# GpSimd adds the second chunk of exponentials to the first; TensorE sums two chunks instead of three

### What does this kernel compute?

```python
def reference(x, ctx, mask, Wq, Wk, Wv, Wo, w_gate_up, w_proj):
    def attention(query, key):                       # G = 4 groups, 4 heads each, dh = 32
        Q = (query @ Wq).reshape(b, q_len, G, Hpg, dh) / math.sqrt(dh)
        K = (key @ Wk).reshape(b, kv_len, G, dh)
        V = (key @ Wv).reshape(b, kv_len, G, dh)
        scores = jnp.einsum('bqghd,bkgd->bghqk', Q, K) + slopes * (k - q)
        scores = jnp.where(mask, scores, neg)
        w = jax.nn.softmax(scores, axis=-1)
        return jnp.einsum('bghqk,bkgd->bqghd', w, V).reshape(b, q_len, 512) @ Wo
    def ffn(x):
        gate, up = jnp.split(x @ ternary_quant(w_gate_up).T, 2, axis=-1)
        return rms_norm(jax.nn.silu(gate) * up) @ ternary_quant(w_proj).T
    x = x + attention(layernorm(x), ctx)
    return x + ffn(layernorm(x))
```

### Which lines change?

GpSimd gets four additions a batch, one for each group: the exponentials of chunk 1 are added to those of chunk 0 in place, after the weighted values of chunk 0 have been read. The sums of exponentials then accumulate over chunk 2 and the combined chunk; the sums over chunk 2 stay early in the next step, those over the combined chunk come two row-score pairs later, ahead of the keys. The counter `pvc_done` now follows the weighted values; `sums_done` follows the sums and `e_added` the additions.

```diff
                 o = o_t[:, :, b * S:(b + 1) * S]
                 pool.tensor_tensor(o, o, rec[:, :].rearrange("p (r n) -> p r n", r=R), ALU.mult).then_inc(o_done, 1)
 
+
+            def add_chunks(b):
+                pool.wait_ge(pvc_done, 3 * b + 1)
+                pool.wait_ge(exp_done, score_pairs(b, 1, 1))
+                for g in range(G):
+                    last = pool.tensor_tensor(e_v[:, 0, g, :], e_v[:, 0, g, :], e_v[:, 1, g, :], ALU.add)
+                last.then_inc(e_added, 1)
+
             def quantize_rest(n):
                 hat, w = w_hat[:, n % 2, :], w_sb[:, n * NCH:(n + 1) * NCH]
                 pool.wait_ge(hat_done, n + 1)
...
                 pool.tensor_tensor(rstd[:, t:t + 1], rstd[:, t:t + 1], half_pow[:, 0:1], ALU.pow).then_inc(rstd2_done, 1)
 
 
+            add_chunks(0)
             for b in range(1, B - 1):
                 pool.wait_ge(mx_read, row_pairs(b + 1, 1, 0))
                 quantize_rest(2 * b - 1)
                 weigh(b - 1)
-            for t in range(3):
-                invert_deviation(t)
+                if b == B - 2:
+                    invert_deviation(0)
+                    invert_deviation(1)
+                add_chunks(b)
+            invert_deviation(2)
             weigh(B - 2)
+            add_chunks(B - 1)
             invert_deviation(3)
             invert_deviation(4)
             weigh(B - 1)
...
             def exp(b, c, p, at):
                 act.wait_ge(sc_done, score_pairs(b, c, p))
                 if b and p == 0:
-                    act.wait_ge(pvc_done, 3 * (b - 1) + c + 1)
+                    if c == 0:
+                        act.wait_ge(sums_done, 2 * b)
+                    elif c == 1:
+                        act.wait_ge(e_added, b)
+                        act.wait_ge(pvc_done, 3 * b - 1)
+                    else:
+                        act.wait_ge(sums_done, 2 * b - 1)
                 act.activation(e_v[:, c, 2 * p:2 * p + 2, :], pair[at][0:KC, :, 0:RS], ACT.Exp).then_inc(exp_done, 1)
 
             def double_abs(n):
...
                 dve.tensor_copy(max_sb[:, :], bank[at][0:MROWS, 0:S // 2].bitcast(BF16)).then_inc(max_copied, 1)
 
             def invert(b):
-                dve.wait_ge(pvc_done, 3 * (b + 1))
+                dve.wait_ge(sums_done, 2 * (b + 1))
                 if b:
                     dve.wait_ge(o_done, b)
                 dve.reciprocal(rec[:, :], bank[DEN][:, 0:RS]).then_inc(rec_done, 1)
...
                         pe.wait_ge(q_copied, 2 * R)
                 for g in range(G):
                     to = slice(g * DH, (g + 1) * DH)
-                    pe.matmul(bank[PV][to, 0:RS], v_sb[0:KC, b % 3, c, to], e_v[:, c, g, :],
-                              start=(c == 0), stop=(c == NC - 1))
+                    last = pe.matmul(bank[PV][to, 0:RS], v_sb[0:KC, b % 3, c, to], e_v[:, c, g, :],
+                                     start=(c == 0), stop=(c == NC - 1))
+                last.then_inc(pvc_done, 1)
 
             def weight_sums(b, c):
-                if c == 0 and b:
+
+                if c == 2 and b:
                     pe.wait_ge(rec_done, b)
+                if c == 0:
+                    pe.wait_ge(e_added, b + 1)
                 for g in range(G):
                     to = slice(g * DH, (g + 1) * DH)
                     last = pe.matmul(bank[DEN][to, 0:RS], ones[0:KC, 0:DH], e_v[:, c, g, :],
-                                     start=(c == 0), stop=(c == NC - 1))
-                last.then_inc(pvc_done, 1)
+                                     start=(c == 2), stop=(c == 0))
+                last.then_inc(sums_done, 1)
 
             def group_means(n, at):
                 pe.wait_ge(abs_done, n + 1)
...
                 row_scores(nxt, 2, 1, B01)
 
                 if b:
+                    weight_sums(b - 1, 0)
                     pe.wait_ge(pv_copied, b)
                 else:
                     pe.wait_ge(q_copied, 5)
...
                     out_projection(2)
                     pe.wait_ge(x2_done, 2)
                 weighted_values(b, 0)
-                weight_sums(b, 0)
                 if more:
                     pe.wait_ge(mean_copied, 2 * b + 2)
                     row_scores(b + 2, 0, 0, B01)
                     pe.wait_ge(exp_done, score_pairs(b, 2, 0))
                     row_scores(b + 2, 0, 1, B23)
                 weighted_values(b, 1)
-                weight_sums(b, 1)
                 pe.wait_ge(exp_done, score_pairs(b, 2, 1))
                 turn_max(nxt, 7)
 
...
             weighted_values(last - 1, 2)
             weight_sums(last - 1, 2)
             out_projection(3)
+            weight_sums(last - 1, 0)
             pe.wait_ge(max_in[last % 2], max_uses(last))
             key_scores(last, 0, 0, B23)
             key_scores(last, 0, 1, B67)
...
             pe.wait_ge(exp_done, score_pairs(last, 0, 1))
             key_scores(last, 1, 1, B67)
             weighted_values(last, 0)
-            weight_sums(last, 0)
             pe.wait_ge(x2_lo, 2)
             turn_tokens(2)
             pe.wait_ge(exp_done, score_pairs(last, 1, 0))
...
             pe.wait_ge(exp_done, score_pairs(last, 1, 1))
             key_scores(last, 2, 1, B67)
             weighted_values(last, 1)
-            weight_sums(last, 1)
             pe.wait_ge(exp_done, score_pairs(last, 2, 0))
             group_means(14, B23)
             pe.wait_ge(exp_done, score_pairs(last, 2, 1))
             weighted_values(last, 2)
             weight_sums(last, 2)
+            weight_sums(last, 0)
             group_means(15, B67)
 
             def gate_up(n):
```

More of the change, by code:

```diff
@@ L179, in layer @@
             sem(n) for n in ("mx_done", "mx_read", "max_h", "max_split", "mt_done", "max_copied"))
-        sc_done, exp_done, pvc_done, pv_copied, rec_done, o_done = (
-            sem(n) for n in ("sc_done", "exp_done", "pvc_done", "pv_copied", "rec_done", "o_done"))
+        sc_done, exp_done, pvc_done, e_added, sums_done, pv_copied, rec_done, o_done = (
+            sem(n) for n in ("sc_done", "exp_done", "pvc_done", "e_added", "sums_done", "pv_copied", "rec_done", "o_done"))
         abs_done, mean_done, mean_copied, scale_done, mask_done, sign_done, signed, hat_done, rest_done, w_done = (
```

### What did one profiled run look like?

One profiled execution on the slowest core, in us unless ns is written; L12 is line 12 of the kernel. 1 busy time (PEld: TensorE's weight loads), 2 busy tenths in 40 slices (PEclk: granted clock), 3 DMA queues, 4 the chain that ended last, 5 costly groups with the idle time before them and its releaser, 6 DMA issues.

```text
span 384.7 us, 5825 instructions
## 1 busy us (share of the span) xinstructions
PE 367.4 (96%) x2286; PEld 179.4 (47%) x2304; DVE 275.6 (72%) x466; ACT 163.9 (43%) x240; POOL 50.2 (13%) x47
## 2 busy tenths in 40 slices
PE   8889999999999999999999998999999999899796
PEld 3545546353535353544343455565444444444242
DVE  2724545689898979798975579789978788799511
ACT  1321244364646454553517544357453445344100
POOL 0310200231314040505121100000010000100000
PEclk9999999999999999999999999999999999999999
DMA  8995399420202020000000000000000000000101
GB/s 300 288 178 112 100 201 200 129 82 3 80 2 80 2 82 1 2 2 1 2 1 2 1 2 2 0 2 0 2 1 0 2 0 3 0 28 27 56 27 55
DMA packets 8582, 19.77 MB, mean 51 GB/s; under 512 B 1727, under 2 KB 4159, under 8 KB 8299
## 3 DMA queue, kind: packets, MB, share of 16 engines
q1 hardware_dynamic: 4604, 12.52, 9.9%
q0 software_dynamic: 3152, 6.29, 9.1%
q10 hardware_dynamic: 799, 0.60, 0.8%
HBM read 23.78 MB, written 1.84 MB: 67 GB/s over the span
## 4 chain that ended last, share of the span: by engine, by line
PE 70%; issue 14%; DVE 8%; ACT 3%; DMA 3%; ACTq 0%; POOLq 0%; POOL 0%; DVEq 0%
PE pair L1010 14%; PE pair L811 6%; PE pair L732 6%; PE pair L759 6%; PE pair L1036 6%; PE pair L790 5%; PE pair L746 5%; PE pair L739 5%; PE pair L798 4%; PE pair L771 3%; DMA q_bias<-q_rows 3%; PE pair L755 3%; DVE wqo L667 2%; PE pair L805 2%; ACT e_sb L368 2%
## 5 line engine op out<-in xcount | busy, mean ns | idle before, releaser
L1010 PE MATMUL pair<-x2t,w_sb 128*128 128x384 f16 (+1 forms) x512 | 99.6, 352 | 0.0
L505 DVE TENSOR_REDUCE row_max<-pair 112x2 f32<-112x750 f32 x64 | 57.7, 934 | 30.3 <-PE pair L759 30.3
L1010 PEld LDWEIGHTS pair<-x2t,w_sb 128*128 128x128 bf16 x512 | 50.0, 98 | 47.8 <-issue 2.0
L368 ACT ACTIVATE e_sb<-pair 125x896 f32<-125x896 f32 x48 | 42.2, 917 | 17.1 <-PE pair L771 16.7
L759 PE MATMUL pair<-k_sb,q_all 32*112 32x375 f32 x256 | 33.0, 473 | 0.0
L444 ACT ACTIVATE ffn_f<-pair 128x384 f32<-128x384 f32 (+1 forms) x32 | 17.2, 538 | 32.2 <-PE pair L1010 32.0
L746 PE MATMUL pair<-xo_t,wqo 128*128 128x448 f32 x64 | 25.7, 547 | 0.8 <-ACT xo_t L342 0.8
L527 DVE RECIPROCAL rec<-pair 128x448 f32<-128x448 f32 x8 | 23.6, 2949 | 3.6 <-PE pair L798 3.6
L373 ACT ACTIVATE w2abs<-w_sb 128x1024 bf16<-128x1024 bf16 x24 | 25.3, 1056 | 1.1 <-DVE w_hat L541 1.1
L811 PE MATMUL pair<-wqo,xo_t 128*128 128x512 f32 x56 | 25.5, 598 | 0.0
L379 ACT ACTIVATE w_scale<-pair 128x1024 bf16<-128x1024 f32 x24 | 24.4, 1017 | 2.4 <-PE pair L805 2.4
(11 more groups left out here) (96 smaller groups left out, 489.7 us busy)
## 6 DMA issues: line engine op xcount, KB each, us to landing
ctx_sb<-ctx_t SPq DMA_DIRECT2D x8, 750.0 KB, 4.5
w_sb<-w_gu POOLq DMA_DIRECT2D x4, 1024.0 KB, 11.6
w_sb<-w_proj POOLq DMA_DIRECT2D x1, 2048.0 KB, 24.0
x_sb<-x SPq DMA_DIRECT2D x7, 256.0 KB, 5.8
out<-wqo SPq DMA_DIRECT2D x7, 256.0 KB, 2.0
wqo<-wq SPq DMA_DIRECT2D x1, 1024.0 KB, 7.8
wqo<-wo SPq DMA_DIRECT2D x1, 1024.0 KB, 5.8
q_bias<-max_sb SPq DMA_DIRECT2D x32, 1.8 KB
```

The source lines that it names most:

```text
L368: act.activation(e_v[:, c, 2 * p:2 * p + 2, :], pair[at][0:KC, :, 0:RS], ACT.Exp).then_inc(exp_done, 1)
L505: dve.tensor_reduce(row_max[:, 2 * p:2 * p + 2, r], pair[at][0:S, :, 0:NKEY], AX_X, ALU.max) \
L1010: last = pe.matmul(bank[to][:, 0:cols], w_gu_v[:, j, c, col:col + P], x2t[:, part, c, at:at + cols], start=(c == 0 and part == 0), stop=(c ...
```

### How fast was the old version?

| | |
|---|---|
| median of 3 runs | 386.34 us (386.0 to 387.23) |
| profiled execution, its own time | 386.82 us |
| its span in the profile | 384.7 us |
| TensorE matmuls busy | 367.4 us, 96% |
| VectorE busy | 275.6 us, 72% |
| ScalarE busy | 163.9 us, 43% |
| GpSimd busy | 50.2 us, 13% |
| granted TensorE clock | full in all slices |
| sums of exponentials on TensorE (line 798) | 192 records, 539 ns each, several at a time |

### Did it help?

The edit cost 7.0% of the run time.

The changed kernel took 414.07 us as the median of 5 runs (413.5 to 416.3), the kernel before 387.15 us (386.0 to 388.54, 5 runs): a ratio of 1.0702, 95% interval 1.0677 to 1.0728. The forecast was 391 us, between 384 and 397. The profiled execution was the longest one, 416.3 us with a span of 414.3 us.

A forecast was written before the change was run, and what follows sets the result against it. The prediction took VectorE's row maxima, which hold a 96% busy TensorE, to set the step. It summed 386.3 + 4.2 (moved sums) - 1.5 (tail) + 2 (GpSimd's additions) = 391 us, between 384 and 397.

The forecast's parts named there:

- the ring: Attention steps: a round of about 19.7 us per batch, from VectorE's row maxima through TensorE's work and quantisation to the maxima again.
- VectorE's maxima hold TensorE: At the second row-score pair, 0.05 us behind the maxima: two sums taken out ahead, 1.7 us, become a wait.
- Had TensorE set the step: Strongest way to the other side: TensorE's own work sets the step, eight sums less give about 380 us; faster 0.22.
- The moved sums lengthen the ring: Between row scores and keys: sums of 0.87 us put back, counted as 0.7 us in six steps, +4.2 us.
- The tail gives back 1.5 us: Tail behind the attention steps: no maxima ahead to wait for, so it may give back some 1.5 us.
- GpSimd's additions cost 2 us: Four 448-wide additions a batch beside VectorE's 16-bit work: if stretched by over 2 us, the sums wait; +2 us added.

### Why was the prediction right in its direction and far too small?

The forecast was 391 us, and 414.07 us came. The main cause is that GpSimd and VectorE exclude each other. GpSimd's four additions of a batch were put beside VectorE's quantisation passes, which have two inputs in SBUF, and these passes stand on the ring that sets the step, the round of waits from the row maxima of one batch to those of the next. Three of them took 1.63, 1.50 and 1.50 us in place of 0.69. Shown by two runs: with the same additions put into the kernel before on a tile that nobody reads, nothing else changed, the time rose from 387.07 to 403.71 us; with the four additions of the changed kernel cut to one of 8 columns it fell from 414.07 to 395.33 us, and the passes were back at 0.69 us.

The Trainium skill's page "SBUF — State Buffer", section "SBUF: two separate sides", says that a VectorE instruction with two SBUF inputs and a GpSimd instruction that reads SBUF lock one port pair against each other: whichever starts first has it for the whole instruction, and the other one stands still. The trace agrees in the sum: the four additions took 6.71 us where 4 x 1.15 = 4.6 us was their own time, and the 2.1 us more are as much as three passes of 0.69 us take. By the starts of the records it does not agree everywhere, and here the measurement decides: the fourth addition of a step began at 142.35 us and took 2.34 us, while a pass that began within it, at 143.02, took its usual 0.68 us.

Step by step:

- **VectorE's maxima hold TensorE, so sums taken out ahead of them become a wait: right, on a thin reading.** With the sums of chunk 1 simply left out of the kernel before, the step stayed at 19.68 us and the time at 385.98 us, ratio 0.9975 (0.9955 to 0.9995). Had TensorE set the step, about 380 us would have come out. But the transposition at 131.01, taken for TensorE's last work ahead of the second pair of row scores, was not the last. In the kernel before the first pair stands between them:

```profile
131.16 0.37 PE L755 MATMUL pair<-k_bias,q_bias 10*112 10x375 bf16 x2
131.36 0.48 PE L759 MATMUL pair<-k_sb,q_all 32*112 32x375 f32 x2
```

So TensorE has no gap there in the profile, and only the 0.05 us between the end of the maxima and the second pair spoke for a hold.

- **The moved sums lengthen the ring by 0.7 us in six steps, 4.2 us: right in the total, in part by luck.** With the additions cut to one of 8 columns, four steps grew by 0.87 us each, the first by 0.13 us and the last by 0.69 us, 4.3 us together.
- **The tail gives back 1.5 us: wrong.** The part ahead of the six steps gave 1 us back, but the stretch between the last transposition of maxima and the first gate product grew from 19.55 to 24.92 us. The last but one batch's sums now stand behind an output projection of 3.7 us; VectorE's inverse waits 3.15 us for them, and TensorE later waits 2.35 us for a row of tokens. With the additions cut to one of 8 columns this wait of 2.35 us is there as well and the stretch is 22.85 us, so the order costs 3.3 us and the full additions, with the slow clock, 2.1 us.
- **GpSimd's additions cost 2 us: this is the step that failed.** The prediction saw that no row showed such a pair of engines, but priced only what would wait for the additions. In fact the matmuls of the sums waited 0.2 us for them in all. What it left out is that VectorE, itself on the ring, is held. In a step at full clock that costs 1.63 + 1.50 - 2 x 0.69 = 1.75 us ahead of the maxima and 1.47 - 0.94 = 0.53 us behind them. With the additions put into the kernel before on a tile that nobody reads, a step at full clock grew by 2.25 us, and 0.87 + 2.25 = 3.12 us is what a step of the changed kernel at full clock has: 22.81 - 19.68 = 3.13. Over the six steps this is 11.8 us in place of 2.
- **The clock was not in the sum at all.** In five steps TensorE waited 2.4 us for the maxima. Behind four of these waits its granted clock fell, as to 0.77 and 0.54 in two stretches of 5 us, that is partly to the 1.2 GHz level, and the eight records of a chunk's sums took 1.72 us in place of 0.94; behind the fifth it stayed at 1.00. With 1.7 us of spare matmuls in the wait the time went from 414.07 to 410.39 us, though one of four runs still took 415.37. The slow stretches shrank but did not vanish, so the wait is one cause of them, and whether it is the only one was not settled.

The profiled spans differ by 414.3 - 384.7 = 29.6 us. By the starts of the transposition of maxima, which each step has once, and of the first gate product this is: exclusion 11.8 us (2.25 in each of five steps, 0.5 in the first), moved sums 4.3 us, slow clock inside the steps 7.5 us (by subtraction: what the steps have beyond the other two terms), the tail 5.4 us, feed-forward 1.6 us, the first part -1.0 us. The feed-forward term is scatter and not the change: from the first gate product to the end the profiles have 170.7 or 172.4 us, 172.4 also in the kernel before with chunk 1's sums left out and 170.7 also in the changed kernel with its wait filled.

### What carries over to other kernels?

Before work goes to an idle GpSimd, look at what VectorE does in the very stretch in which GpSimd would run it: in this kernel, beside passes with two SBUF inputs both stood in turn, beside maxima and reciprocals that read PSUM neither was stretched. Then ask whether VectorE's passes there are on the ring that sets the step, even when TensorE is the busiest engine on the page. And work that is saved on one engine ahead of a wait for another is worth nothing (0.25% here), while the same work put back behind that wait was paid in full (0.87 us a step).

### What did the runs show of the hardware beyond that?

- The exclusion hits only some operations: GpSimd's own 1024-wide passes, which run beside VectorE's maxima and reciprocals, took 2.12 us in every kernel, and the maxima took 0.93 us in the mean with the additions beside them or not.
- In the changed kernel a TensorE that is busy 92% of the span lost its full clock in the middle of the kernel, behind four of five waits of 2.4 us. In the other profiles the clock stayed at 1.00 through all attention steps where the wait was 0.68 us (additions cut short), and fell behind five of ten waits of 0.9 to 1.1 us (wait filled; additions put into the kernel before).
